# A projection's matmuls issued as four 32-column tiles in place of one of full width

### Which function is being tuned?

```python
def attn(x, proj_weight, attn_weight, value_weight, out_w, out_b):   # x: layernormed, (4, 4096, 1024)
    h = einsum('bse,end->bsnd', x, proj_weight)                      # 16 heads of 64
    q = einsum('bsnd,ndh->bsnh', h, attn_weight)
    w = softmax(einsum('bsnh,brnh->bsnr', q, h) / 64)
    v = einsum('brnd,ndh->brnh', h, value_weight)
    return einsum('bsnr,brnh->bsnh', w, v).reshape(b, s, -1) @ out_w.T + out_b

x = x + attn(layernorm(x), ...)
x = x + ffn(layernorm(x), w_gate, w_up, w_down)   # ternary weights, 8-bit activations
```

### Which lines change?

Each matmul of the projection with a stationary tile of 128 x 128 becomes four with stationary tiles of 128 x 32, put side by side in the array's columns (`tile_position`). Each streams the same 512 columns of rows and writes its own 32 partitions of the same bank. A step has 64 matmuls in place of 16. Waits, buffers and the order of all else stay.

```diff
@@ -678,9 +678,11 @@
                     if s == 4 and j == 0 and c == 0:
                         te.wait_ge(a_pw, 16)
                         te.wait_ge(v_pw, 16)
-                    mm = te.matmul(ph[s % 4][:], w[:, c, p * 128:(p + 1) * 128],
-                                   l[:, b % 2, c, :], start=(j == 0 and c == 0),
-                                   stop=(j == 1 and c == 7))
+                    for g in range(4):
+                        o = p * 128 + 32 * g
+                        mm = te.matmul(ph[s % 4][32 * g:32 * g + 32, :], w[:, c, o:o + 32],
+                                       l[:, b % 2, c, :], start=(j == 0 and c == 0),
+                                       stop=(j == 1 and c == 7), tile_position=(0, 32 * g))
             mm.then_inc(t_h, 1)
             if tile_after(s) is not None:
                 if tile_after(s) == 16:
```

### What did one profiled run look like?

The page is one execution under the profiler, slowest core; times in us unless marked ns, Lnnn a source line. Parts: engine busy times, 40 slices in busy tenths (PEclk is TensorE's granted clock), DMA queues, the critical chain, the costliest instruction groups (busy, mean ns, idle before and its releaser), DMA issues.

```text
span 2709.2 us, 75745 instructions; the slowest of 8 cores (2684.1 to 2709.2 us)
## 1 busy us (share of the span) xinstructions
PE 2579.2 (95%) x30996; PEld 1427.8 (53%) x30996; DVE 2017.5 (74%) x2297; ACT 1781.6 (66%) x1524; POOL 260.7 (10%) x386
## 2 busy tenths in 40 slices
PE   3888989999999999999899999998899999999998
PEld 2444434665755656656556566664444444444444
DVE  5776658988999999999899999897654554554553
ACT  5676658998999989999799989994322222222221
POOL 1233221001000010010010100000000000000000
PEclk9999878999999999999999999999999999999999
DMA  6799942132132221322222322114301001001000
GB/s 184 244 315 294 292 110 66 53 91 85 53 107 61 89 88 53 100 68 75 94 80 69 96 57 77 53 53 142 109 24 47 24 24 47 24 24 47 16 9 24
DMA packets 88915, 241.58 MB, mean 89 GB/s; under 512 B 40192, under 2 KB 40320, under 8 KB 80384
## 3 DMA queue, kind: packets, MB, share of 16 engines
q1 hardware_dynamic: 69504, 182.18, 22.2%
q0 software_dynamic: 19072, 54.55, 6.1%
HBM read 181.76 MB, written 42.07 MB: 83 GB/s over the span
## 4 chain that ended last, share of the span: by engine, by line
PE 79%; issue 5%; ACT 5%; DVE 4%; DMA 4%; DVEq 2%; POOLq 0%; POOL 0%; ACTq 0%; SPq 0%
PE av L744 22%; PE ps L731 14%; PE pf_d L837 8%; PE pf_u L864 8%; PE pf_g L856 8%; PE psm L775 8%; PE pf_d L803 4%; PE ph L681 4%; ACT w L1013 2%; PE ps L633 1%; DVE wlo L1310 1%; DVEq L1227 1%; PE pf_t L823 1%; DMA raw<-wuT 1%; DMA rc_d<-rcp 1%
## 5 line engine op out<-in xcount | busy, mean ns | idle before, releaser
L1310 DVE SCALAR_TENSOR_TENSOR wlo<-w 128x1536 bf16<-128x1536 bf16 (+1 forms) x768 | 1182.7, 1578 | 110.8 <-ACT w L1013 70.9
L1013 ACT ACTIVATE w<-ps,cb,esc 128x1536 f32<-128x1536 f32 (+1 forms) x768 | 1113.6, 1492 | 159.9 <-PE ps L731 157.2
L731 PE MATMUL ps<-qq,hb 128*32 128x512 f16 x8192 | 623.0, 382 | 14.3 <-DVEq L1227 5.9
L744 PE MATMUL av<-w,vv 128*32 128x512 bf16 x8192 | 554.7, 393 | 5.0 <-DVE at L1331 2.7
L731 PEld LDWEIGHTS ps<-qq,hb 128*32 128x32 f16 x8192 | 301.4, 96 | 194.9 <-issue 58.5
L744 PEld LDWEIGHTS av<-w,vv 128*32 128x32 f16 x8192 | 271.5, 96 | 187.7 <-issue 35.8
L744 PE MATMUL av<-wlo,vv 128*32 128x512 bf16 x4096 | 305.0, 382 | 11.5 <-DVE wlo L1310 11.5
L775 PE MATMUL psm<-w,onesb 128*32 128x512 bf16 x2048 | 313.6, 399 | 0.0
L775 PE MATMUL psm<-wlo,onesb 128*32 128x512 bf16 x2048 | 292.4, 383 | 0.0
L1067 ACT ACTIVATE f_sg<-pf_g,f_sc 128x512 f32<-128x512 f32 x128 | 87.8, 687 | 250.9 <-PE pf_g L856 250.3
L856 PE MATMUL pf_g<-f_wg,f_xT 128*128 128x512 fp8e4 x1024 | 243.6, 381 | 2.6 <-ACT f_xT L1050 1.4
(11 more groups left out here) (182 smaller groups left out, 2355.2 us busy)
## 6 DMA issues: line engine op xcount, KB each, us to landing
xa<-x_full SPq DMA_DIRECT2D x32, 512.0 KB, 12.4
raw<-wgT SPq DMA_DIRECT2D x8, 2048.0 KB, 12.0
raw<-wuT SPq DMA_DIRECT2D x8, 2048.0 KB, 11.7
raw<-wdT SPq DMA_DIRECT2D x8, 2048.0 KB, 12.1
raw<-wgT SPq DMA_DIRECT2D x16, 1024.0 KB, 6.7
raw<-wuT SPq DMA_DIRECT2D x16, 1024.0 KB, 5.8
raw<-wdT SPq DMA_DIRECT2D x16, 1024.0 KB, 5.8
h_d<-hst POOLq DMA_DIRECT2D x96, 128.0 KB, 6.2
```

The lines of the kernel that those rows point to most:

```text
L731: mm = te.matmul(score(hx, m)[32 * g:32 * g + 32, i * 512:(i + 1) * 512], hb[:, p % 2, hx, rc * 128 + 32 * g:rc * 128 + 32 * g + 32], qq[p ...
L744: mm = te.matmul(av[32 * g:32 * g + 32, :], v[:, g // 2, rc, o:o + 32], w[g // 2], start=(first and rc == 0), stop=(last and rc == 31), ti ...
L1013: ac.activation(w32[:, t % 3, hx, 0:512 * m], score(hx, m), AFT.Exp, bias=cb[:, p % 2, 2 * sc + hx:2 * sc + hx + 1], scale=esc[:, 0:1]).th ...
L1310: v.scalar_tensor_tensor(wlo[:, t % 3, hx, 0:512 * m], w16[:, t % 3, hx, 1:1024 * m:2], -65.0 / 64, w32[:, t % 3, hx, 0:512 * m], ALU.mult ...
```

### How fast was the old version?

| what | us |
|---|---|
| median of 3 runs | 2875.36 |
| lowest and highest of the 3 | 2694.21, 3033.92 |
| the profiled execution's own time | 2710.75 |
| its span on the slowest core (core 3) | 2709.2 |
| spans of the 8 cores | 2684.1 to 2709.2 |
| TensorE busy (PE) | 2579.2 (95%) |
| VectorE busy (DVE) | 2017.5 (74%) |
| ScalarE busy (ACT) | 1781.6 (66%) |
| chain that ended last, line 681 (projection) | 4% of the span |
| chain that ended last, all of TensorE | 79% of the span |

### What was predicted before the run?

The prediction took TensorE, busy for 285.2 of 334 us, to bound the projection. Tiles saved nothing and passages added about 4 us to 2710.75 us, giving 2715 us, no change, range 2675 to 2880.

### Did it help?

Change in run time: +0.18%.

The changed kernel takes 2699.23 us in the median of 20 runs, the kernel before 2697.61 us, timed in turn on the same chip. The ratio is 1.0018, 95% interval 1.0009 to 1.0026: 0.0018 x 2698 = 5 us more, small but clear of zero. (Of the 20 executions 9 before and 5 after ran at a disturbed clock, up to 3036 us; the two medians still hold these, the ratio leaves them out, and so do all that follow.) The profiled execution took 2699.13 us, its slowest core, again core 3, 2697.6 us.

The account below looks back on a forecast made before the run.

Parts of the forecast that it names:

- the prediction's sum: Whole kernel: 2710.75 us plus about 4 us for passages between tiled and full-width work gives 2715 us.
- Step 1: Projection: four 32-column tiles run at once, 64 x 53 ns = 3.4 us a group against 3.44 us, so nothing saved.
- Step 2: Projection: changing between tiles and transpositions costs 0.17 us, some 35 times, 6 us, about 4 us where TensorE waits anyway.
- Step 3: Projection: same clock expected, averaging 0.91; at 1.00 throughout, 285 us of work would shrink by at most 26 us.
- Step 4: Whole kernel: the sum of about 4 us more was called no change, with chance 0.80 of within 2%.
- The level: Whole kernel: the absolute forecast of 2715 us, built on a starting time of 2710.75 us.
- The way to end slower: Projection: instructions arriving by DMA come late; a 1 us stall per group gives 2775 us; slower by over 2%: 0.14.

### Why was the prediction wrong, and where it was right?

The prediction said: no change, 2715 us. Measured was a small, clear slowdown: ratio 1.0018 (1.0009 to 1.0026), 5 us, to 2699.23 us. Timed twice more, on two chips, the ratio was 1.0032 (1.0005 to 1.0058) and 1.0021 (0.9994 to 1.0048).

**Main cause.** The passages between tiles and full-width work are shown to cost time; a lower granted clock is the probable rest. First, TensorE pays 0.10 us each time it goes from full-width work into tiles and 0.10 us coming out: between the transpositions and the first product it takes 0.55 us where it took 0.45, between the last products and the next transpositions 1.83 us where it took 1.73, some 35 times, 7 us. Waits for rows hide most of it: timed twice more, at equal clock (from a fit of each core's span against its clock) the changed kernel's cores are 1.7 us longer (0.7 to 2.7). With 64 round trips (one half of each step in tiles, one at full width) it was 2.8 us, with 512 (chunk by chunk) 63 us. With tiles in one half of the stage alone, some 18 round trips, it was 2.8 and 0.5 us, so a few passages are at the edge of what the runs resolve. Second, on the two chips where both kernels' clocks were recorded, the changed kernel was granted less: 0.9828 for 0.9851, and 0.9848 for 0.9870. At 10.3 us for 0.01 of clock that is 0.23 x 10.3 = 2.4 us. Together 1.7 + 2.4 = 4.1 us, and the mean core was 3.5 and 4.5 us longer. The time counts the slowest core, where the stretches of low clock weigh more: 7.7 and 6.5 us. How the first 5 us divide can't be said, since the clocks of the kernel before were recorded for one execution only. In the two profiled executions the cores without a long stretch had 0.93 to 0.95 of the clock in the projection before and 0.91 to 0.93 after, yet the mean clock of all cores and of the whole kernel was the same: 0.987 in that one execution before, 0.987 in the 15 after.

That the prediction's sum, 4 us more, lies near the 5 us measured is partly luck: the passages left less than it gave them, and the rest, as far as the later timings tell, came with a clock that it held fixed.

**Step 1, four tiles side by side cost no more than one full width: right.** 32 narrow matmuls take 1.72 to 1.73 us as eight wide ones did.

**Step 2, a round trip of 0.17 us, 35 of them, about 4 us after waits: right in kind, off in size twice.** The 0.17 us was read on the way out of the tiles in attention, and the way in was left out, though the same rows show it (eight transpositions behind tiles took 0.55 us there, eight at full width 0.45); in the projection it is 0.10 each way, 0.2 together. Against that, the waits hide more than was allowed for, and 1.7 us are left, not 4. On one core TensorE waited 55.3 us for VectorE's low parts before the change and 48.0 us after it, part of which the core's lower clock may have filled. A kernel that gives TensorE 6 us more of full-width work in the stage showed none of it (-0.1 us at equal clock, -1.2 to 0.9).

**Step 3, the clock stays since the work per column is the same: probably wrong.** The 0.91 that it started from was read on a core with a long stretch of low clock; cores without one had 0.93 to 0.95. In the two later timings the mean clock was lower by 0.0023 and 0.0022, in 10 runs against 14 and 10 against 19; chance gives that in 0.3% of draws, and in 4% for the second chip alone, where the fall was forecast. Why it falls isn't shown. Tiles early in the stage alone and late in the stage alone had it as well, and two tiles of 64 columns too. A mix of half tiled and half full-width work did not (0.9867 for 0.9865). In the profiles the long stretches at 0.81 start anywhere from 50 to 320 us, on full-width work too (from 300 us in the kernel before), so these runs don't tell whether the tiles start them. With a passage at every chunk, TensorE busy for 327 of 334 us, the clock rose to 0.9936 and no core of four runs was at 0.980, so it is not the mere share of busy time.

**Step 4, from "about 4 us more" to "no change": wrong.** This is the step that turned the verdict. The sum came out at 4 us more; runs of one kernel agree well enough for 20 of them to resolve 2 us (the interval of the ratio is 0.0009 to either side, 2.4 us). The sum should have been kept: slower, by about 0.15%.

**The level.** 2715 stood on the profiled execution of 2710.75 us, in which cores 2 and 3 had a long stretch at 0.81 of the clock. The kernel before has its middle at 2697.61 us, 13 us lower, so the absolute number was high by 16 us for a reason outside the change. The range, up to 2880, rested on executions at a disturbed clock and was wider than the question needed.

**The way to end slower, instructions that come late: did not happen.** Instructions took 277 DMA packets for 253, and the weight loads of the projection idled for 20.6 us where they had idled for 21.4.

### What carries over to other kernels?

Side-by-side column tiles that together fill the array run at the pace of one full-width matmul, so splitting wins nothing by itself; what it costs is counted in passages between tiled and full-width work, 0.2 us the round trip here. Count the passages and subtract the waits they fall into. Where the effect is a few us on eight cores, compare cores at equal granted clock: in these runs the clock moved the time of one and the same program by as much as the change did.

### What did the runs show of the hardware that was not expected?

- A passage costs 0.10 us each way whether two or four tiles are in use: 1.82 and 1.83 us for the products ahead of transpositions (1.73 at full width), 0.54 and 0.55 us for the transpositions ahead of products (0.45).
- Eight cores running the same program don't share one clock. Two neighbours together had stretches at 0.81, nearly all of some 160 us, starting anywhere from 50 to 320 us, while other cores were at 1.00, also in attention with TensorE over 90% busy. In the changed kernel's first profile they were short, 4 to 16 us, and every core had some.
- Cutting the streamed columns from 512 to 128, with a full weight load for each, costs TensorE only 1.78 us for 1.73 in a half step: a weight load hides behind 128 columns.
- The same program timed twice on one chip had mean clocks of 0.9880 and 0.9865, and mean spans of its cores of 2688.1 and 2689.6 us.
